# Products of zeros at the start, an earlier split of x's second piece, and token statistics a slot earlier in steps 2 to 5

**Profiler page.** How to read it: one execution, slowest core, us unless ns; L and a number is a source line. 1 busy time by engine, 2 the same in 40 slices (tenths; PEclk the granted TensorE clock), 3 DMA queues, 4 the chain that set the end, 5 groups by cost and what they waited for, 6 DMA issues and landing times.

```text
span 801.3 us, 20507 instructions
## 1 busy us (share of the span) xinstructions
PE 747.2 (93%) x6674; PEld 690.3 (86%) x6674; DVE 620.6 (77%) x1645; ACT 471.6 (59%) x998; POOL 375.4 (47%) x390
## 2 busy tenths in 40 slices
PE   4678999999999999999999999998998879899987
PEld 4568999999999999999999999997786778799982
DVE  2255878888888888888888888898987569788855
ACT  3444666656565656665565656555553377699940
POOL 3643233766555565656564555654443453122200
PEclk9988999999999999999999999999999989999989
DMA  6421132332211112211221111111124112122205
GB/s 187 138 75 40 40 110 94 101 102 67 55 51 50 48 49 55 65 47 49 51 67 52 48 50 50 50 27 56 44 67 167 30 39 78 41 64 66 60 11 153
DMA packets 44269, 53.97 MB, mean 67 GB/s; under 512 B 13651, under 2 KB 31251, under 8 KB 43696
## 3 DMA queue, kind: packets, MB, share of 16 engines
q1 hardware_dynamic: 30048, 38.84, 17.0%
q0 software_dynamic: 12544, 12.87, 5.8%
q10 hardware_dynamic: 1616, 1.48, 0.6%
HBM read 42.69 MB, written 10.26 MB: 66 GB/s over the span
## 4 chain that ended last, share of the span: by engine, by line
PE 76%; DVE 10%; ACT 4%; issue 3%; DMA 2%; POOL 2%; DVEq 1%; ACTq 1%; SPq 0%
PE ps L452 10%; PE psO L590 9%; PE ps L453 8%; PE ps L454 8%; PE psO L672 6%; PE psS L612 6%; PE psS L538 4%; PE ps L524 3%; PE psO L718 3%; PE psV L557 3%; PE ps L718 3%; PE psV L635 2%; PE psS L607 2%; DVE qkv L972 2%; DVE qkv L975 2%
## 5 line engine op out<-in xcount | busy, mean ns | idle before, releaser
L1331 POOL DMA_INDIRECT expert_rows<-hn,slot x128 | 168.0, 1313 | 67.9 <-DVE slot L1172 35.5
L1264 POOL TENSOR_TENSOR x_lo<-x_raw,x_hi 128x752 fp32r<-128x752 f32 x64 | 114.9, 1797 | 141.7 <-ACT x_hi L777 141.7
L972 DVE SCALAR_TENSOR_TENSOR qkv<-ps,taps,qkv 128x368 f32<-128x368 f32 x192 | 113.9, 593 | 73.6 <-ACT qkv L785 69.0
L785 ACT ACTIVATE qkv<-ps,taps 128x372 f32<-128x372 f32 x192 | 108.7, 567 | 88.1 <-PE ps L454 85.5
L975 DVE SCALAR_TENSOR_TENSOR qkv<-ps,taps,qkv 128x364 f32<-128x364 f32 x192 | 114.6, 597 | 6.8
L452 PE MATMUL ps<-x_hi,wtok_hi 128*128 128x376 f32 x256 | 94.4, 369 | 14.0 <-DVE wtok_lo L960 9.1
L590 PEld LDWEIGHTS psO<-vrow,probT 93*93 93x93 f32 x1024 | 93.9, 163 | 4.8 <-ACT probT L827 3.2
L590 PE MATMUL psO<-vrow,probT 93*93 93x65 f32 x1024 | 94.3, 246 | 2.1 <-DVE resid L1107 0.8
L453 PE MATMUL ps<-x_lo,wtok_hi 128*128 128x376 f32 x256 | 88.0, 344 | 0.0
L454 PE MATMUL ps<-x_hi,wtok_lo 128*128 128x376 f32 x256 | 87.6, 342 | 0.0
L452 PE MATMUL ps<-xnT_hi,wqkv_hi 128*128 128x372 f32 x192 | 77.5, 404 | 8.2 <-DVE qkv L975 5.0
(11 more groups left out here) (197 smaller groups left out, 1582.5 us busy)
## 6 DMA issues: line engine op xcount, KB each, us to landing
x_raw<-in_x SPq DMA_DIRECT2D x64, 376.0 KB
w1s<-in_w POOLq DMA_DIRECT2D x8, 512.0 KB
w<-in_w SPq DMA_DIRECT2D x4, 1024.0 KB
out<-resid SPq DMA_DIRECT2D x16, 160.0 KB, 2.4
xsE<-expert_rows SPq DMA_DIRECT2D x36, 64.0 KB, 1.8
xs<-expert_rows SPq DMA_DIRECT2D x36, 64.0 KB, 1.8
xs<-expert_rows POOLq DMA_DIRECT2D x36, 64.0 KB, 2.1
expert_rows<-hn,slot POOLq DMA_INDIRECT x128
```

Source lines behind the costliest of these rows:

```text
L785: nc.scalar.activation(qkv[u][:, k, :, :], psP[(k + 1) % 2][:, 0:GT].rearrange("p (b n) -> p b n", n=NT), ACT.Copy, scale=taps[:, k, 2:3]) ...
L972: nc.vector.scalar_tensor_tensor(dst[:, :, 1:NT], src[:, :, 0:NT - 1], taps[:, k, 1:2], dst[:, :, 1:NT], ALU.mult, ALU.add).then_inc(tap1_ ...
L1264: nc.gpsimd.tensor_tensor(x_lo[u][:, 0:PIECE], x_raw[u][:, :], x_hi[u][:, 0:PIECE].bitcast(F32), ALU.subtract)\
L1331: nc.gpsimd.indirect_dma_start(rows, bass.IndirectOffsetOnAxis(slot[1 - u][:, c:c + 1], 0), hn[1 - u][:, c % GB, :], None)\
```

**Old kernel.**

| what | value |
| --- | --- |
| median of 3 runs | 800.21 us (799.69 to 801.07) |
| profiled execution, its own time | 802.93 us |
| span of the profile | 801.3 us |
| TensorE busy, whole span | 747.2 us (93%) |
| VectorE / ScalarE / GpSimd busy | 620.6 / 471.6 / 375.4 us |
| chain that ended last, share of TensorE | 76% |
| TensorE busy in each ten us from 70 to 110 us | 10.00 us |
| first token product begins | 9.07 us |

**Reference program.**

```python
h = tokens(x, W, b)                                   # einsum over patches, (64, 93, 128)
h = h + attention(layernorm(h))                       # second norm with gamma, beta inside; q, k, v:
                                                      #   y = wd0*y[n-2] + wd1*y[n-1] + wd2*y[n];  causal, ALiBi, softmax, wout
h = h + ffn(layernorm(h))                             # top-2 of 16; h = silu(x w1), mean over an expert's rows, then w2
# layernorm(h) = (h - mean) / sqrt(var + 1e-5)
```

**Change tried.** Three things. TensorE runs 14 products of a 128x128 tile of zeros into psV ahead of its first step. ScalarE rounds x's second piece right after the first of the four token-weight pieces, in place of after the fourth. In steps 2 to 5 the token statistics run in slot 0 on VectorE (before: slot 2), GpSimd's part in slot 1 (before: 2), and the normalising activations at the end of slot 1 (before: slot 2). Beside that the rounding of the projection weights in step 1 moves from slot 1 to slot 2, behind the normalising activations.

```diff
--- before.py
+++ after.py
@@ -298,6 +298,12 @@
         def stages(t):
             return Stage([0 <= t - k < NG for k in range(6)])
 
+        WARM = 14
+
+        def norm_soon(t):
+
+            return isinstance(t, int) and 2 <= t < LOOP_FROM
+
         FULL = Stage([True] * 6)
         LOOP_FROM, LOOP_PAIRS = 6, (NG - 8) // 2
         LAST_T = NG + 4
@@ -524,6 +530,10 @@
                         mm = nc.tensor.matmul(psP[i % 2][:, j * 128:(j + 1) * 128], wtile[i % NX][:, j * 128:(j + 1) * 128],
                                               xsQ[q % 2][:, c * 128:(c + 1) * 128], start=True, stop=True)
                     mm.then_inc(up_mm, 1)
+
+            pe.wait_ge(zeros_ready, 1)
+            for _ in range(WARM):
+                nc.tensor.matmul(psV[:, 0:128], zeros[:, :], zeros[:, :], start=True, stop=True)
 
             def step(t, u, f):
                 for s in range(GB):
@@ -790,6 +800,9 @@
             for s in range(GB):
                 ac.wait_ge(tok_w_in[s], 16)
                 nc.scalar.activation(wtok_hi[:, s, :, :], wtok_raw[:, s, :, :], ACT.Copy).then_inc(wtok_hi_done, 1)
+                if s == 0:
+                    ac.wait_ge(x_in[1], 16)
+                    high(1, 1)
 
             def normalise(g, rstd, shift, dst, s_shift, s_done):
 
@@ -853,16 +866,21 @@
                                              scale=gam[:, 0:1]).then_inc(xnT_evac, 1)
                         wait(ac, xnT_evac, t)
                         nc.scalar.activation(xnT_hi[1 - u][:, :], xnT[:, :], ACT.Copy).then_inc(xnT_hi_done, 1)
-                    if f.tok and f.more(t, s):
+                    if f.tok and f.more(t, s) and not (isinstance(t, int) and t == 0 and s == 0):
                         ac.wait_ge(x_in[(s + 1) % 2], t * (16 * GB // 2) + (16 * ((s + 1) // 2) + 16))
                         high(t * GB + (s + 1), (s + 1) % 2)
-                    if f.norm and s == 2:
+                    if f.norm and s == 2 and not norm_soon(t):
                         normalise(t - 1, rstd, shift, xn, ln_shift, xn_ready)
+                    if isinstance(t, int) and t == 1 and s == 2:
+                        ac.wait_ge(proj_w_in, 16 * 6)
+                        nc.scalar.activation(wqkv_hi[:, :, :], wqkv_raw[:, :, :], ACT.Copy).then_inc(wqkv_hi_done, 1)
                     if f.gate and s == 1:
                         wait(ac, scattered[u], (t - u - 4) * (16 * GB))
                         normalise(t - 4, rstd2, shift2, hn[u], ln2_shift, hn_ready)
                     if f.proj:
                         tap2(t, u, 3 * s + 1)
+                    if f.norm and s == 1 and norm_soon(t):
+                        normalise(t - 1, rstd, shift, xn, ln_shift, xn_ready)
                     if f.scat and s == 0:
                         if prev:
                             ac.wait_ge(a_tr, n)
@@ -892,9 +910,6 @@
                         quad_copy(q)
                     if f.proj:
                         tap2(t, u, 3 * s + 2)
-                    if isinstance(t, int) and t == 1 and s == 1:
-                        ac.wait_ge(proj_w_in, 16 * 6)
-                        nc.scalar.activation(wqkv_hi[:, :, :], wqkv_raw[:, :, :], ACT.Copy).then_inc(wqkv_hi_done, 1)
                     if isinstance(t, int) and t == 0 and s == GB - 1:
                         ac.wait_ge(small_in, 16 * 5)
                     if f.tok and s == GB - 1:
@@ -1075,6 +1090,9 @@
                         dve.wait_ge(taps_ready, 1)
                     if f.proj:
                         conv(t, u, 3 * s)
+                    if f.norm and s == 0 and norm_soon(t):
+                        dve.wait_ge(res_evac, t)
+                        stats(t - 1, stat, mv, ln_stat, ln_mv)
                     if prev:
                         o = heads(psO, DH + 1)
                         dve.wait_ge(pv_mm, n)
@@ -1282,7 +1300,7 @@
                         scatter(t - 5, u, 0, 2 * GB)
                     if f.scat and f.gate and not f.attn and s == 0:
                         scatter(t - 5, u, 0, 5)
-                    if f.norm and s == 2:
+                    if f.norm and s == (1 if norm_soon(t) else 2):
 
 
                         wait_apart(pool, ln_mv, t)
```

**Estimate beforehand.** The prediction took TensorE to bound the kernel from 70 us on, with other things setting the pace before. Its sum was 800.2 - 2 (start) - 3 (step 2's chain) - 3 (step 2's clock) = 792 us, range 787 to 798.

**After the run.** About level: a run takes 0.29% less time than it did.

The changed kernel takes 799.25 us in the median of 20 runs (794.85 to 801.42), the kernel before 801.17 us in 20 runs beside it (799.37 to 805.36). The ratio is 0.9971, 95% interval 0.9958 to 0.9984: faster by 0.29%, some 2.3 us, where 8 us were forecast.

What follows compares the result with a forecast made beforehand.

Steps and rivals of the forecast that it cites:

- Step 2 returns 3 us by taking the statistics and GpSimd's power off the chain: Step 2, 52.23 to 56.89 us: statistics and GpSimd's power go into idle time, 1.65 us of activations stay; returns 3 us.
- 3 us by keeping the clock up: Step 2, from 56 us: without TensorE's gap the clock mostly stays up; some 30 products to 68 us give 3 us.
- The price of a product at half clock: TensorE in step 2: 0.27 us a product at half clock against 0.18 us at full clock.
- What the first 70 us give reaches the end nearly whole: From 70 us on TensorE is busy 10.00 of every 10 us, so earlier gains or losses reach the end nearly whole.
- In steps 3 to 5, where TensorE is already full, nothing is to be expected: Steps 3 to 5: TensorE is already full, so the move gives nothing there.
- The start gives 2 us: Start: x's second piece, rounded near 8.2 in place of 10.41 us, releases the fourth piece's load; counted as 2 us.
- The products of zeros bring the clock up ahead of 9 us: Start: zeros on idle TensorE can raise its clock before 9 us at no cost; saving mostly within the start's 2 us.
- The strongest way to the other side: Steps 2 to 5: activations delay TensorE about 1.5 us a step, clock drops, start gains 2 us: 804 us; slower 0.06.

**Why the prediction was wrong.**

The prediction was 792 us, 8 us under the kernel before. The measured gain was 2.3 us (ratio 0.9971, 0.9958 to 0.9984), and the time of 799.25 us lies outside the range of 787 to 798 us. The main cause of what was measured is a gain of 5.55 us in step 2, of which the same edit takes back 3.15 us in steps 3 to 5, while the start's edits, from which 2 us were expected, gave next to nothing in the profiled execution. The kernel before also took 801.17 us beside the changed one, 1 us more than the 800.21 us from which the sum started.

Step by step:

- Step 2 returns 3 us by taking the statistics and GpSimd's power off the chain, and 3 us by keeping the clock up. Right in the whole. The changed kernel gained 5.55 us in this step, and its granted clock stayed at 1.00 in the step's second half, where it had been at 0.50 for 10.2 us. With the move made in step 2 alone and beside it only the projection weights rounded later, the kernel led by 6.34 us after step 2 and by 6.35 us in step 15, and took 797.14 us against 801.36 us. With the move left out of step 2 and made in steps 3 to 5, the clock fell to 0.50 for 10.2 us again and step 2 won nothing. The two halves of the sum were not measured apart. The price of a product at half clock was read low: the 0.27 us came from a window with four short transposes in it, and the token and projection products ran at 0.31 us against 0.17 us. That the clock comes back with the work is also what the Trainium skill has in "TensorE: Matmul & The Clock Gate", Part 1: "the default state is throttled, and activity releases the throttle". The trace agrees: before, the clock fell in a gap of 3.31 us in TensorE's work and was back at 1.00 at 67.4 us, with the engine busy for 7.98 of the 8.80 us before; in the changed kernel no gap in that part of the step is longer than 1.24 us, and the clock stays up.
- What the first 70 us give reaches the end nearly whole. Right up to step 15: from step 6 on no lead moved by more than 0.1 us. Behind it, in the last third, leads moved by up to 2.7 us, as a kernel that was 3.38 us behind in step 15 ended 0.67 us behind. And the steps from 3 to 5, which begin near 68 us in the kernel before, are themselves changed.
- In steps 3 to 5, where TensorE is already full, nothing is to be expected. Wrong, and this is the step that failed. A full engine has nothing to win from an earlier statistic, and it can lose. With the move made in steps 3 to 5 alone the kernel fell behind by 1.21, 0.98 and 0.98 us, 3.2 us in all. In slot 1 of these steps the four normalising activations (1.54 us on the chain) now stand in front of ScalarE's copy of the attention's output, for which TensorE's output projection waits; ScalarE takes its instructions in order. TensorE's waits for that copy are 0.16, 0.73 and 0.75 us in the three steps, and the eight products behind each take 0.24 us more. The last two waits are longer, and on the chain of these steps four more activations, those of the norm ahead of the routing, stand in the same slot; that they are the reason was not tested. With only the normalising activations put back to slot 2, steps 4 and 5 lost nothing and step 3 lost 0.81 us. That rest goes with the statistics and GpSimd's part. In step 3 VectorE's statistics stand ahead of the row maxima, and TensorE waits 0.5 us for the scores behind these. With all of it put back in steps 3 to 5, the lead held to 0.03 us through them, and the kernel took 795.29 us against 802.40 us.
- The start gives 2 us. Wrong. The rounding of the second x piece began at 7.93 us in place of 10.31 us, as said, and the fourth piece, whose load had waited for it, came at 15.28 us in place of 16.44 us. But the third piece's rounding waits for the end of the first token product, and this ran at 0.31 us a matmul, at half clock, as before. So the third piece came at 13.22 us against 13.15 us, and the ninth, for which step 2 waits, at 36.08 us against 35.99 us. Without the zeros and with the old order of the splits the ratio was 0.9968 (0.9948 to 0.9988), with them 0.9971 (0.9958 to 0.9984); these intervals could still hide 1 us. The reading that went wrong was that a rounding which moves forward pulls all the loads behind it with it. The third piece's rounding waited for the first token product in the kernel before, too (2.02 us of idle time ahead of it), and nothing had made that product faster. Luck had a part in the profiled execution: in two others with the same start the ninth piece came at 34.72 and 35.26 us, and with the move in step 2 alone the kernel that had the start's edits led by 7.31 us after step 2, the one without them by 6.34 us. So the start gave about 1 us at best, and never 2.
- The products of zeros bring the clock up ahead of 9 us. They do, but it did not stay up. They ended at 6.73 us, TensorE was idle for 2.70 us, and the clock was at half from 9.0 to 12.5 us. With 26 products, which end at 8.80 us, the first token product ran at 0.17 us a matmul, the ninth piece came at 35.09 us, and the lead was 1.1 us more to the end of step 5. One execution with 14 products did as well, so one profile doesn't show that the longer run of zeros was the cause. In the time of seven runs that microsecond didn't show (0.9971 again, 0.9958 to 0.9984), so its worth in the median stays open.
- The strongest way to the other side named the right mechanism, the activations in front of the attention's copies, and priced it at 1.5 us in each of four steps, with the clock falling as before and the kernel at 804 us. The activations cost 0.4 us in step 3 and 1.0 us in each of steps 4 and 5; the other 0.8 us of step 3 are not theirs. In step 2 they still stood on the chain for 1.54 us, for which the sum had allowed, and the clock did not fall. The sum with 3 us for steps 3 to 5 is 800.2 - 8 + 3 = 795 us, within the range; with nothing for the start as well it is 797 us.

**What to carry to other kernels.**

A statistic or a normalisation that is moved forward in a pipeline should be moved only in the steps where its wait ends last; in the steps where TensorE is already full the same move can put work in front of what feeds TensorE. Look first at what already stands in the slot: here TensorE waited 0.16 us for the attention's copy where one normalisation stood ahead of it, and 0.73 and 0.75 us where two did. One condition, step 2 alone in place of steps 2 to 5, is worth 3.15 us, more than the whole measured gain of 2.3 us, and the times agree (ratio 0.9918 with it, 0.9971 without, on intervals that don't meet). When one wait at the start is shortened, read what the next piece of work waits for: a second condition that ends later takes the gain. Products that are to raise the clock are safest when they run up to the first real one: with 2.1 to 2.9 us between them the clock fell in two executions of three, and in the one with 0.39 us between them it did not.

**What the runs showed that I had not expected.**

In one execution of the changed kernel TensorE's clock fell to half 2.3 us into an idle gap of 2.70 us. In another kernel with the same start and a gap of 2.94 us it stayed up, and in a third with a gap of 2.11 us it fell 0.7 us after the engine had taken up work again. The Trainium skill says in "TensorE: Matmul & The Clock Gate", Part 1, that the number of slow matmuls at a kernel's start is "run-variable"; these starts agree: of the twelve matmuls of the first token product all, none and all but the first three ran at half clock, with the third x piece rounded at 13.22, 11.93 and 12.90 us.

The granted clock also goes with much of the spread of the times. In the 20 runs of the changed kernel the fastest, 794.85 us, had a mean granted clock of 0.987, and the slowest, 801.42 us, one of 0.976. That spread of 6.6 us is nearly three times the gain, so leads at marked moments of the trace were needed beside the times to tell some of these kernels apart.
